# Decoder layer on eight cores: first keys from mixed inputs, second chunk's keys behind the first output projection

### What does this kernel compute?

```python
xk = x * time_mix_k + xx * (1.0 - time_mix_k)      # x normalised, xx = x one token earlier
k = jnp.einsum('btc,dc->btd', xk, W_key)           # likewise v and r
w = -jnp.exp(time_decay)
...
def step(carry, kv_t):                             # wkv, over time
    no2 = jnp.maximum(w + o, kt)
    A2 = jnp.exp(w + o - no2)
    B2 = jnp.exp(kt - no2)
    return ((A2 * p + B2 * vt, A2 * q + B2, no2), y)
...
x = x + jnp.einsum('btc,dc->btd', sr * wkv, W_output)
...
inp = retained @ Wi.T + bi                         # second block, over time
gate = jax.nn.sigmoid(inp @ Wg.T + bg)
blended = gate * state + (1.0 - gate) * inp
state = jnp.tanh(blended @ A.T + inp @ Bm.T)
```

### What does the change do?

The first chunk's keys no longer use scaled weights: VectorE mixes the transposed, normalised input by halves (`mix_keys`), and TensorE multiplies that by the unscaled key weights (`mixed_keys`), 4 matmuls in place of 16. The scaled key weights are still made, for later chunks, and stand behind the scaled value weights in the lists. For the first chunk VectorE adds the decay in the difference (`decay_difference`), one exponential takes the place of two, and the product of exponential and value (`weigh`) goes from GpSimd to VectorE. The second chunk's normalisation, its transposes, their copy and its keys move behind the first output projection, with other pieces of the lists moved around them. The second chunk's input is loaded ahead of the value and receptance weights.

```diff
@@ -219,6 +219,7 @@
                           for n, w in (("st", 6), ("mv", 2), ("ve", 1), ("rs", 1)))
 
         xnT = sb("xnT", [P, H, B + T * B])
+        xk_now, xkT = (sb(n, [P, H, FIRST.n]) for n in ("xk_now", "xkT"))
         yT, ret, inp, tau, ginp = (pair(sb, n, [P, H, TOKMAX]) for n in ("yT", "ret", "inp", "tau", "ginp"))
 
 
@@ -256,6 +257,7 @@
         s_st, s_mv, s_ve, s_rs, s_xn = ([sem(f"{n}{k}") for k in range(3)]
                                         for n in ("s_st", "s_mv", "s_ve", "s_rs", "s_xn"))
 
+        s_xk_now, s_xkT, s_xnT_half = sems("s_xk_now", "s_xkT", "s_xnT_half")
         pe_xnT, s_xnT, s_unmix = sems("pe_xnT", "s_xnT", "s_unmix")
         s_w_now, s_w_before = ([sem(f"{n}_{i}") for i in "kvr"] for n in ("s_w_now", "s_w_before"))
         pe_kvr = sems("pe_k", "pe_v", "pe_r")
@@ -304,7 +306,7 @@
 
         def kvr_bank(s, i):
 
-            return (ps_a, ps_f, ps_gu[0])[i] if s.c == 0 else ps_a
+            return (ps_x, ps_f, ps_gu[0])[i] if s.c == 0 else ps_a
 
         def triples(first, n):
 
@@ -340,6 +342,10 @@
             eng.tensor_tensor(hb(num[s.set][:]), hb(fp[s.set][:]), hb(vseg[s.set][:, :, :, 1:s.seg]),
                                ALU.add).then_inc(s_num, 1)
 
+        def weighted(eng, s):
+            eng.tensor_tensor(hb(bvseg[s.set][:, :, :, 1:s.seg]), hb(bseg[s.set][:, :, :, 1:s.seg]),
+                              hb(vseg[s.set][:, :, :, 1:s.seg]), ALU.mult).then_inc(s_bv, 1)
+
         def quotient(eng, s):
             wait(eng, s_numg, s.c + 1)
             wait(eng, s_rec, recs(s.c + 1))
@@ -383,9 +389,9 @@
             load_x(CHUNKS[0])
             sp.dma_start(cols[:], cols_d).then_inc(ld_small, 16)
             weight("wk", wk, wk_d)
+            load_x(CHUNKS[1])
             weight("wv", wv, wv_d)
             weight("wr", wr, wr_d)
-            load_x(CHUNKS[1])
             sp.dma_start(cin[:], ctx_d).then_inc(ld_ctx, 16)
             weight("wo", wo, wo_d)
             weight("a", a32, a_d)
@@ -488,8 +494,7 @@
             def weigh(s):
                 wait(pool, s_exp, 3 * s.c + 2)
                 wait(pool, s_kvr[1], s.c + 1)
-                pool.tensor_tensor(hb(bvseg[s.set][:, :, :, 1:s.seg]), hb(bseg[s.set][:, :, :, 1:s.seg]),
-                                   hb(vseg[s.set][:, :, :, 1:s.seg]), ALU.mult).then_inc(s_bv, 1)
+                weighted(pool, s)
 
             def gate_y(s):
 
@@ -511,7 +516,7 @@
 
             run(None, start=[
                 (rstd, FIRST, 0), (mix_weights_r, True), (mix_weights_r, False), (rstd, SECOND, 0),
-                (weigh, FIRST), (numerator, pool, FIRST), (gate_y, FIRST),
+                (numerator, pool, FIRST), (gate_y, FIRST),
                 (carry, FIRST, oseg, kseg, s_o, carried_o), (carry, FIRST, qseg, bseg, s_q, carried_q),
                 (carry, FIRST, pseg, bvseg, s_p, carried_p), (rstd, FIRST, 1),
                 (carry, FIRST, rseg, cseg, s_retr, carried_r),
@@ -566,6 +571,10 @@
 
             def evac_norm(s):
                 wait(act, pe_xnT, s.c + 1)
+                if s is FIRST:
+                    act.activation(xnT[:, 0, B:B + s.end * B], halves(ps_a, s)[:, 0], ACT.Copy).then_inc(s_xnT_half, 1)
+                    act.activation(xnT[:, 1, B:B + s.end * B], halves(ps_a, s)[:, 1], ACT.Copy).then_inc(s_xnT, 1)
+                    return
                 act.activation(xnT[:, :, B + s.first * B:B + s.end * B], halves(ps_a, s), ACT.Copy)\
                     .then_inc(s_xnT, 1)
 
@@ -587,9 +596,10 @@
                 act.activation(taur1[:], taur[s.set][:], ACT.Copy, bias=1.0).then_inc(s_taur1, 1)
 
             def exp_decay(s):
-                if s.c == 0:
-                    act.wait_ge(s_wdec, 1)
                 wait(act, s_dif[0], s.c + 1)
+                if s is FIRST:
+                    act.activation(hb(aseg[s.set][:, :, :, 1:s.seg]), hb(dif[0][s.set][:]), ACT.Exp).then_inc(s_exp, 1)
+                    return
                 for h in range(H):
                     last = act.activation(aseg[s.set][:, h, :, 1:s.seg], dif[0][s.set][:, h], ACT.Exp,
                                           bias=wdec[:, h:h + 1])
@@ -682,10 +692,11 @@
                                ACT.Identity, bias=nmagic16[:, 0:1]).then_inc(s_hqT[q], 1)
 
             run(step, start=[
-                (mix_weights_now, 0), (evac_norm, FIRST), (mix_weights_now, 1), (evac_k, FIRST),
-                (exp_decay, FIRST), (evac_v, FIRST), (exp_key, FIRST), (exp_bonus, FIRST), (denominator, FIRST),
-                (evac_norm, SECOND), (evac_r, FIRST), (one_more, FIRST), (square_ctx, FIRST),
-            ] + [(weight_sum, *mj) for mj in SUM_START] + [
+                (evac_norm, FIRST), (mix_weights_now, 1), (mix_weights_now, 0), (evac_k, FIRST),
+                (exp_key, FIRST), (exp_decay, FIRST), (exp_bonus, FIRST), (evac_v, FIRST), (denominator, FIRST),
+                (evac_r, FIRST), (one_more, FIRST), (square_ctx, FIRST),
+            ] + [(weight_sum, *mj) for mj in SUM_START[:2]] + [(evac_norm, SECOND)]
+                + [(weight_sum, *mj) for mj in SUM_START[2:]] + [
                 (evac_k, SECOND), (evac_inp, FIRST), (evac_gate, FIRST),
             ], pre=[
                 (-47, evac_norm), (-33, evac_k), (-30, square_ctx), (-29, exp_decay), (-28, exp_key), (-27, exp_bonus), (-26, evac_v),
@@ -854,6 +865,22 @@
                 dve.wait_ge(ld_small, 16)
                 dve.tensor_scalar(unmix[:], cols[:, 2:5, :], -1.0, 1.0, ALU.mult, ALU.add).then_inc(s_unmix, 1)
 
+            def mix_keys(s):
+
+                dve.wait_ge(s_unmix, 1)
+                for h in range(H):
+                    dve.wait_ge((s_xnT_half, s_xnT)[h], 1)
+                    dve.tensor_scalar(xk_now[:, h], xnT[:, h, B:B + s.n], cols[:, 2, h:h + 1], None, ALU.mult)\
+                        .then_inc(s_xk_now, 1)
+                    dve.wait_ge(s_xk_now, h + 1)
+                    dve.scalar_tensor_tensor(out=xkT[:, h], in0=xnT[:, h, 0:s.n], scalar=unmix[:, 0, h:h + 1],
+                                             in1=xk_now[:, h], op0=ALU.mult, op1=ALU.add).then_inc(s_xkT, 1)
+
+            def weigh(s):
+                wait(dve, s_exp, 3 * s.c + 2)
+                wait(dve, s_kvr[1], s.c + 1)
+                weighted(dve, s)
+
             def mix_weights_before(i):
 
                 dve.wait_ge(s_unmix, 1)
@@ -865,11 +892,20 @@
             def scan_max(s):
 
                 if s.c == 0:
-                    dve.wait_ge(s_seg, 3)
+                    dve.wait_ge(s_seg, 2)
                 wait(dve, s_kvr[0], s.c + 1)
                 wait(dve, carried_o, s.c)
                 dve.tensor_tensor_scan(flat(oseg[s.set]), flat(dec_seg[s.steps]), flat(kseg[s.set]), 0.0,
                                        ALU.add, ALU.max).then_inc(s_o, 1)
+
+            def decay_difference(s):
+
+                wait(dve, s_o, s.c + 1)
+                for h in range(H):
+                    last = dve.scalar_tensor_tensor(out=dif[0][s.set][:, h], in0=oseg[s.set][:, h, :, 0:s.steps],
+                                                    scalar=wdec[:, h:h + 1], in1=oseg[s.set][:, h, :, 1:s.seg],
+                                                    op0=ALU.add, op1=ALU.subtract)
+                last.then_inc(s_dif[0], 1)
 
             def scan_q(s):
                 wait(dve, s_exp, 3 * s.c + 2)
@@ -1025,14 +1061,14 @@
                     .then_inc(s_hqT[q], 1)
 
             run(step, start=[
-                (stats1, FIRST), (unmixed,), (norm1, dve, FIRST), (mix_weights_before, 0), (constants,),
-                (mix_weights_before, 1), (retention_decay,), (stats1, SECOND), (scan_max, FIRST),
-                (difference, dve, FIRST, 0), (difference, dve, FIRST, 1), (difference, dve, FIRST, 2),
-                (norm1, dve, SECOND), (scan_q, FIRST), (bonus_q, FIRST), (scan_p, FIRST), (bonus_p, FIRST),
-                (reciprocal, FIRST, 0), (quotient, dve, FIRST), (retention, FIRST), (residual1, FIRST),
-                (stats2, FIRST), (norm2, dve, FIRST), (retained, FIRST), (recurrence_weights, 0),
-                (recurrence_weights, 1), (recurrence_weights, 2), (recurrence_weights, 3), (gated_inp, dve, FIRST),
-                (fill, 0),
+                (stats1, FIRST), (unmixed,), (norm1, dve, FIRST), (constants,),
+                (mix_keys, FIRST), (stats1, SECOND), (mix_weights_before, 1), (mix_weights_before, 0),
+                (scan_max, FIRST), (difference, dve, FIRST, 1), (decay_difference, FIRST), (difference, dve, FIRST, 2),
+                (scan_q, FIRST), (bonus_q, FIRST), (weigh, FIRST), (scan_p, FIRST), (bonus_p, FIRST),
+                (reciprocal, FIRST, 0), (quotient, dve, FIRST), (norm1, dve, SECOND), (retention_decay,),
+                (residual1, FIRST), (stats2, FIRST), (retention, FIRST), (norm2, dve, FIRST), (retained, FIRST),
+                (recurrence_weights, 0), (recurrence_weights, 1), (recurrence_weights, 2), (recurrence_weights, 3),
```

(23 more changed lines are left out.)

### Where does the old version spend its time?

One profiled execution on the slowest core, in us unless ns is written; L12 is line 12 of the kernel. 1 busy time (PEld: TensorE's weight loads), 2 busy tenths in 40 slices (PEclk: granted clock), 3 DMA queues, 4 the chain that ended last, 5 costly groups with the idle time before them and its releaser, 6 DMA issues.

```text
span 172.5 us, 5742 instructions; the slowest of 8 cores (170.4 to 172.5 us)
## 1 busy us (share of the span) xinstructions
PE 156.4 (91%) x2278; PEld 122.4 (71%) x2278; DVE 125.2 (73%) x525; ACT 82.0 (48%) x293; POOL 54.3 (31%) x131
## 2 busy tenths in 40 slices
PE   0398967999999998999999999999999999999793
PEld 0297736678688978887999898669976666566441
DVE  4637865789888588999987898796756377846462
ACT  2506902577277677754344753323263333165420
POOL 4152520521445649743172843030213000002100
PEclk9999999999999999999999999999999999999999
DMA  4999960000000000000000000000000000000000
GB/s 61 271 304 342 344 232 4 2 4 0 6 0 4 6 0 4 0 6 0 4 6 0 4 0 4 30 4 0 6 4 2 4 30 4 0 4 32 4 0 30
DMA packets 3339, 7.59 MB, mean 44 GB/s; under 512 B 496, under 2 KB 1648, under 8 KB 2928
## 3 DMA queue, kind: packets, MB, share of 16 engines
q1 hardware_dynamic: 3312, 7.22, 13.8%
HBM read 6.69 MB, written 0.52 MB: 42 GB/s over the span
## 4 chain that ended last, share of the span: by engine, by line
PE 74%; DVE 12%; ACT 5%; issue 3%; DMA 3%; POOL 1%; SPq 0%; DVEq 0%; ACTq 0%
PE ps_rec L1073 21%; PE ps_rec L1094 14%; PE ps_a L1136 10%; PE ps_rec L1099 9%; PE ps_x L1112 4%; PE ps_rec L1186 4%; DMA wk<-in_wk 3%; PE ps_gu L1228 3%; PE ps_x L1250 2%; PE ps_f L1118 2%; DVE gs_hi L724 2%; PE ps_f L1136 2%; PE ps_x L1118 1%; DVE st L841 1%; DVE qseg L877 1%
## 5 line engine op out<-in xcount | busy, mean ns | idle before, releaser
L1073 PE MATMUL ps_rec<-warm 128*128 128x512 f16 (+2 forms) x246 | 67.1, 347 | 0.0
L547 ACT ACTIVATE ps_ring<-ps_rec 128x8 f32<-128x8 f32 x127 | 20.6, 162 | 61.0 <-PE ps_rec L1099 57.5
L1094 PEld LDWEIGHTS ps_rec<-gs_hi,a_hi 128*128 128x128 f16 x508 | 31.7, 96 | 19.7 <-DVE gs_hi L724 15.9
L1094 PE MATMUL ps_rec<-gs_hi,a_hi 128*128 128x4 f16 x508 | 42.8, 169 | 1.6 <-DVE gs_hi L724 1.3
L1094 PE MATMUL ps_rec<-gs_hi,a_lo 128*128 128x4 f16 x508 | 41.3, 167 | 0.0
L724 DVE SCALAR_TENSOR_TENSOR gs_hi<-tau,ps_ring 128x8 f16<-128x8 f32 x127 | 21.3, 168 | 21.1 <-ACT ps_ring L547 19.5
L1094 PEld LDWEIGHTS ps_rec<-gs_hi,a_lo 128*128 128x128 f16 x508 | 32.8, 97 | 0.1
L1099 PE MATMUL ps_rec<-gs_lo,a_hi 128*128 128x4 f16 x508 | 32.7, 169 | 0.0
L728 DVE TENSOR_TENSOR_SCAN gs_lo<-ps_ring,gs_hi 128x24 f16<-128x24 f32 x127 | 26.2, 207 | 4.3
L1073 PEld LDWEIGHTS ps_rec<-warm 128*128 128x128 f16 x246 | 21.1, 96 | 8.4
L1099 PEld LDWEIGHTS ps_rec<-gs_lo,a_hi 128*128 128x128 f16 x508 | 21.2, 96 | 0.0
(11 more groups left out here) (174 smaller groups left out, 271.9 us busy)
## 6 DMA issues: line engine op xcount, KB each, us to landing
w_in<-in_gate SPq DMA_DIRECT2D x1, 1024.0 KB, 10.1
w_in<-in_up SPq DMA_DIRECT2D x1, 1024.0 KB, 12.8
w_in<-in_down SPq DMA_DIRECT2D x1, 1024.0 KB, 15.5
xin<-in_x SPq DMA_DIRECT2D x4, 128.0 KB, 10.1
cin<-in_ctx SPq DMA_DIRECT2D x1, 512.0 KB, 6.6
out<-ot SPq DMA_DIRECT2D x4, 128.0 KB, 1.7
wk<-in_wk SPq DMA_DIRECT2D x1, 256.0 KB, 4.8
wv<-in_wv SPq DMA_DIRECT2D x1, 256.0 KB, 5.0
```

The costliest lines, as they stand in the source:

```text
L547: act.activation(state, halves(ps_rec[s.p], s)[:, :, k * B:(k + 1) * B], ACT.Tanh, scale=1.0 / PRE_SCALE).then_inc(s_state, 1)
L1073: pe.matmul(spare[:, 0:w], warm[:, 0:P], warm[:, 0:w], start=not add, stop=True, skip_group_check=add)
L1094: pe.matmul(out(m), w[:, k2, m * P:(m + 1) * P], gs_hi[q][:, :, k2, 2], start=False, stop=False, skip_group_check=True)
```

### How long did it take before?

| | before |
|---|---|
| time, median of 3 runs | 174.4 us (173.66 to 174.51) |
| profiled execution, own time | 174.29 us |
| its span on the slowest core | 172.5 us |
| TensorE (PE) busy | 156.4 us, 91% |
| VectorE (DVE) busy | 125.2 us, 73% |
| ScalarE (ACT) busy | 82.0 us, 48% |
| GpSimd (POOL) busy | 54.3 us, 31% |
| chain that ended last | PE 74%, DVE 12%, ACT 5%, issue 3%, DMA 3% |

### What was predicted before the run?

A serial opening of about 30 us, then 127 recurrence steps, bound the kernel. Terms: 2.3 (keys' copy) + 0.2 (to the quotient) - 0.2 (second keys late) = 2.3 us, from 174.4 to 172.1 us, range 171.2 to 173.5.

### Faster or slower?

The kernel needs nearly the same time, 0.35% less.

| | before | after |
|---|---|---|
| time, median of 20 runs each | 174.08 us | 173.44 us (172.31 to 175.01) |
| ratio | | 0.9965, 95% interval 0.995 to 0.9981 |
| span of the profiled execution, slowest core | 172.5 us | 171.4 us |
| TensorE busy | 156.4 us | 155.8 us |
| VectorE busy | 125.2 us | 126.6 us |

The kernel became 0.35% faster, about 0.6 us, where 2.3 us were forecast. The profiled pair stands 1.1 us apart, more than the medians.

The account below looks back on a forecast made before the run.

Parts of the forecast that it names:

- Recurrence untouched, opening counted one for one: Whole kernel: the 127 recurrence steps stay alone, so what the opening of about 30 us gains or loses arrives at the end.
- Keys' copy 2.3 us earlier: Opening, ScalarE: its copy of the first keys starts near 9.3 instead of 11.62 us, behind both weight scalings.
- The number of matmuls: Opening, TensorE: the first keys need 4 matmuls, about 0.94 us, in place of 16 in 3.76 us.
- Scans to quotient even to 0.3 us better: Opening, maximum scan to quotient, 7.3 us before: one exponential for two, weighting on VectorE; even to 0.3 us better.
- Second keys 0.2 us late for the second normalisation's transposes: Behind the first output projection: second keys, 2.05 us, end about 0.2 us too late for the second normalisation, giving that back.
- The way to slower: TensorE's fast stretch late or lost before the output projection: second keys 3.76 us, projections doubled, near 176.5 us; slower 0.06.

### Why the forecast of 2.3 us was wrong

The forecast was 172.1 us in a range of 171.2 to 173.5; 173.44 us was measured, a gain of 0.6 us. The main cause: the change took the second chunk's keys out of the stretch ahead of the first output projection, TensorE stood idle there for up to 2.3 us, and on some cores its granted clock fell to half for about 3 us, in or ahead of the projection and into the second keys. Over 19 of the 20 executions of the changed kernel 50 of 152 cores show a mean clock under 0.995 (called fallen here); their median span is 171.2 us, that of the other 102 cores 170.25. The time is that of the slowest core of eight, so one such core can be enough: the three executions without one took 172.31, 172.44 and 173.16 us, the other 16 took 173.5 us in the median. In 11 of these 16 the slowest core was a fallen one and in one it tied; in the other four a core at full clock was slowest, with 171.8 to 172.4 us, and no profile of these executions shows why it was late. A core seen late at full clock, with the second keys put back ahead of the projection, took 173.2 us; its value weights could be scaled only at 9.45 us. With four more matmuls without result in the gap, no core fell and the time was 172.64 us; with four fewer, 174.74 us.

By this the fall took 0.8 us, about half of the 1.7 us by which the gain fell short. The other half was not taken apart run by run; 0.31 us on every core, told last below, is part of it.

Point by point:

- **Recurrence untouched, opening counted one for one.** Right: 141.7 to 141.9 us from the first step to the end on every core of both kernels.
- **Keys' copy 2.3 us earlier.** 1.8 us from slowest core to slowest core; over the eight cores it starts at 9.96 to 11.82 us before and 8.96 to 9.88 us after. The forecast took the value weights as landed by 7.59 us. Their load is now issued behind the second input's, at 2.58 instead of 2.10 us; they could be scaled only at 8.20 us on the slowest core, and the copy of the keys waited for both scalings (9.81 us). How much of this the load order caused is not shown, since no run put it back. That the scalings and not the matmuls would hold the copy up was right for the slowest core. The number of matmuls was wrong: the profile's 16 rows became 8, not 4 (8 matmuls of the source became 4), and these took 2.05 us where 0.94 was forecast; on the cores with early weights the keys themselves set the copy, at 8.96 to 9.24 us.
- **Scans to quotient even to 0.3 us better.** 0.48 us better from the copy on. So up to the output projection the gain was 2.33 us, close to the 2.5 us forecast to that point, in part by luck: the copy came 0.5 us short and the stretch behind it 0.3 us better.
- **Second keys 0.2 us late for the second normalisation's transposes.** This step failed: it moved them away from the front of the projection and priced them at 2.05 us, as in the kernel before, where TensorE had just been busy, and gave the projection itself no extra cost. On the slowest core they took 2.72 us and came 0.64 us late, and the stretch of the projection ahead of them cost 0.42 us more. On the two other fallen cores of that execution the projection took 2.04 instead of 1.10 us, and the second keys were at most 0.11 us late. On the cores that kept their clock the keys were 0 to 0.23 us late, as forecast.
- **The way to slower.** The forecast's strongest case for a slower kernel was that TensorE's fast stretch is lost in the idle gap ahead of the projection, so that the second keys and the projections run at the slow pace. This mechanism is the one that acted. But it was taken as all or nothing, 176.5 us, and left out of the likeliest case. It acts on a third of the cores and costs each about 1 us; 16 of 19 executions had at least one such core.
- **Not forecast at all:** 0.31 us on every core, because the retention scan on VectorE now runs beside GpSimd's addition, 0.51 us instead of 0.19. That the two are linked was shown by moving the scan away (0.19 us again); that this alone would have sped the kernel up was not: with the scan moved and the gap filled the time stayed at 172.64 us. Half of the 0.31 us went to the residual, which then waited for the scan, and on three of eight cores the second keys held the next step up.

Still open is what the new place of the second keys is worth by itself. With them put back ahead of the projection the kernel took 174.41 us with a wide spread (172.59 to 175.37), with 8 of 72 cores fallen, the one that was profiled at a later wait, and others late; the three executions in which no core fell took 172.59, 172.78 and 173.25 us, so at full clock the place is worth a few tenths at most, as far as so few can tell.

### What carries over to other kernels?

Work that is moved off a stretch leaves a gap on its engine. Here the price of the gap on TensorE was paid by the matmuls behind it (2.04 for 1.10 us), so look at the granted clock per core and per microsecond, not at the mean over the span. Where the slowest of several cores sets the time, a cost that hits each core one time in three belongs in the likeliest case: here some core had it in 16 of 19 executions, and it set the time in 11 of them. After a gain at one place, follow the chain to the next wait: a part that was hidden (here the value weights' load, GpSimd's addition, the second keys) can take some of it.

### What did the runs show of the hardware?

- TensorE's clock fell from 1.00 to 0.50 behind gaps of 1.99, 2.29 and 2.34 us in one execution and held behind gaps up to 1.60 us; with four fewer matmuls without result in the gap it held through 2.16 and 2.18 us on two cores, and with four more through 1.73 us. So the length of this one gap does not settle it. The same kernel fell on 0 to 6 cores from one execution to the next. The Trainium skill, page "TensorE: Matmul & The Clock Gate", section "HAM oscillation — how this bites in real kernels", tells of a kernel whose waits put the array back to half clock so that the next work starts cold. The trace agrees on what follows a wait, with 2.04 us for an output projection that takes 1.10 us at full clock, though the waits here were shorter than those the page tells of.
- In the opening, four rows of value or receptance matmuls take 1.06 us at first and 0.61 us later, although the profile gives a clock of 1.00 for both; 1.06 us is also what four rows of the second keys took at a granted 0.50 (core 4, with four fewer matmuls in the gap). In the kernel after, the pace changed near 10.3 us on core 2 and near 13.0 us on core 4. The early core was through with its receptances and fillers early, waited 2.34 us for the quotient and fell to half clock; the late one waited 0.89 us and did not. The three cores that changed pace first, by about 11.5 us, are the three with the longest gaps, and the three that fell.
- A GpSimd operation on one number per partition took 0.51 us beside a VectorE scan, ending when the scan did, and 0.19 us without it. The Trainium skill, page "GPSIMD Engine Reference", section "8. Key points", says that GpSimd shares its SBUF interfaces with VectorE and contends with instructions that have two SBUF inputs; the scan has two, and the trace agrees.
